# Self-attention scores in row tiles of 32, the causal mask written into PSUM early, first loads in another order, and three weight rests moved from VectorE to GpSimd

## The chip, the cores and the metric

The program runs on the eight cores of one Trainium2 chip. Each core computes one row of the batch and nothing crosses between cores. The time is device microseconds of the slowest core; lower is better. Engines are called PE (TensorE), DVE (VectorE), ACT (ScalarE), POOL (GpSimd) and SP (SyncE, which only issues DMAs here).

## The reference

Two decoder layers on x (100 tokens x 256 per core), each of them a self attention, a cross attention over a context of 361 rows x 192, and a mixture of experts:

```python
x = x + _L0_attn_ref(_layernorm(x), ...)     # 16 heads of 16, no bias, no mask
x = x + _L0_xattn_ref(_layernorm(x), ...)    # 16 heads, masked context
x = x + _L0_ffn_ref(_layernorm(x), ...)      # 16 experts, 4 of them per token, and a shared one
x = x + _L1_attn_ref(_layernorm(x), ...)     # 16 heads of 16, biases, causal, output projection
x = x + _L1_xattn_ref(_layernorm(x), ...)    # one head of 256, biases
x = x + _L1_ffn_ref(_layernorm(x), ...)      # 8 experts, 2 of them per token
```

The self attention, which the change touches in both layers, is

```python
scores = jnp.einsum('bhtd,bhsd->bhts', q, k) / jnp.sqrt(HD)     # HD = 16
scores = jnp.where(causal, scores, -jnp.inf)                    # layer 1 only
attn = jnp.einsum('bhts,bhsd->bhtd', jax.nn.softmax(scores), v)
```

## The kernel before

Every engine has one instruction stream, written out by hand; the engines meet in semaphores. The order of instructions on an engine is the order of the code, so a wait holds everything that is written behind it on its engine.

**Start.** SP issues the loads of x, the context, its weights, the mask and then the weight chunks of the first FFN; ACT issues wqkv, ident, hmask and causal. PE runs eight matmuls on zeros (`keep_warm(8, 0)`, L1090), waits for `ident`, turns the normalized x (L1009) and projects it (L1019).

**Self attention (`self_attention(s)`, s is the layer).** Four projections give keys and queries for heads 0 to 7 (m = 0) and 8 to 15 (m = 1), with 128 rows of 8 heads x 16. A score matmul contracts all 128 rows, so the keys of one head stand alone in a column block of `kst` whose other rows are zero: `kst` is 128 x 16 heads x 100. DVE makes the half for m = 0 (L706, L708: two instructions of 128x400), ACT copies the second keys out of PSUM (`k1`, L466, L468) and POOL makes the half for m = 1 (L357, two of 128x400). PE then does four score matmuls of 128 x 400 columns (L1051), in layer 1 each behind a matmul that puts the causal mask into the bank (L1050). DVE takes the maximum and subtracts (L715, L717), ACT takes the exponential (L478), PE turns (L1059), ACT copies (L482), PE multiplies with V (L1066).

**Weights.** All FFN weights are split into a rounded part and a rest so that three fast matmuls give an exact enough product (L1227, L1228, L1229). ACT rounds (`round_weights`, L457), POOL subtracts (`rests`, L371). POOL also computes the inverse deviation of every layer norm (`inverse_deviation`, L346) between such pieces, so the norm waits for a piece that has begun. DVE makes some rests of layer 1 (L687): those of the list `DVE_STAGE2`, between its own work in the first FFN (L956 to L959), and later ones.

**Layer 1's first matmuls.** Ahead of the layer norm 3, PE computes `query_keys(0)` (L1295) and a row `bqkx` x keys (L1301), which ACT copies into `rowX` (L614); the row is added to cross-attention scores much later (L1324).

## Time and profile before

| | before |
|---|---|
| median of 3 runs | 156.88 us (156.33 to 157.0) |
| the profiled execution | 155.69 us |
| its span, first to last instruction, on its slowest core (6) | 153.9 us |
| spans of cores 0 to 7 | 153.5, 152.1, 153.8, 151.0, 153.3, 152.1, 153.9, 151.0 |
| busy share of the span: PE, DVE, ACT, POOL | 90%, 55%, 61%, 69% |
| HBM traffic | 26.8 MB read |

A busy share says how long an engine had an instruction in hand, averaged over stages with different limits. The chain of waits says which work stood last at each point; it goes through PE for 59% of the span and through DMA for 21%. "Idle before <- releaser" behind a row gives the time the engine stood still before it and what let it go.

### The profile page before, as it was taken

How to read it: one execution, taken by the hardware profiler on the slowest of the kernel's cores; microseconds unless marked ns; L12 is line 12 of the kernel's file. 1: busy time of each engine (PE TensorE's matmuls, PEld its weight loads, DVE VectorE, ACT ScalarE, POOL GpSimd, SP SyncE). 2: the span in 40 equal slices, each digit the busy share in tenths (PEclk: the TensorE clock that was granted, in tenths of full speed). 3: DMA queues.
4: the chain of work that ended last, by engine and by line, in shares of the span. 5: the costliest groups of instructions: out<-in, count | busy, mean ns of one | idle time of the engine just before them, and what ended most of it. 6: DMA issues, size and time to landing. Idle time of an engine off the chain costs nothing.

```text
span 153.9 us, 2714 instructions; the slowest of 8 cores (151.0 to 153.9 us)
## 1 busy us (share of the span) xinstructions
PE 138.3 (90%) x934; PEld 110.7 (72%) x938; DVE 85.4 (55%) x231; ACT 94.6 (61%) x204; POOL 106.1 (69%) x100
## 2 busy tenths in 40 slices
PE   6199999999997998989999878999999699989992
PEld 2086685856864676856685544799999599979992
DVE  0425728699864646996751625534434489735231
ACT  2112676599997598967866572453554999754230
POOL 1306126699849999809999572999087699999800
PEclk9956999999999999999999999999999999999999
DMA  4896725999951999989300000004699999800000
GB/s 97 234 269 201 299 77 139 318 260 295 313 179 32 332 328 355 353 299 403 156 4 0 0 0 0 4 0 122 227 357 305 322 312 317 298 0 0 0 4 27
DMA packets 6429, 27.84 MB, mean 181 GB/s; under 512 B 1692, under 2 KB 3024, under 8 KB 4496
## 3 DMA queue, kind: packets, MB, share of 16 engines
q1 hardware_dynamic: 5874, 26.77, 52.4%
q10 hardware_dynamic: 542, 0.90, 2.4%
q8 instruction: 8, 0.13, 0.3%
q14 instruction: 5, 0.04, 0.1%
HBM read 26.82 MB, written 0.10 MB: 175 GB/s over the span
## 4 chain that ended last, share of the span: by engine, by line
PE 59%; DMA 21%; DVE 9%; issue 4%; ACT 3%; POOL 0%; ACTq 0%; SPq 0%; DVEq 0%
DMA w_raw<-ffn_in 17%; PE ps L1227 8%; PE ps L1228 7%; PE ps L1229 7%; DMA ident<-ident_in 4%; PE ps L1051 4%; PE ps L1019 4%; PE ps L1066 3%; PE ps L1165 3%; PE ps L1059 2%; PE ps L1004 2%; PE ps L1185 2%; PE ps L1295 2%; PE ps L1009 2%; PE ps L1257 2%
## 5 line engine op out<-in xcount | busy, mean ns | idle before, releaser
L371 POOL TENSOR_TENSOR w_rest<-w_raw,w_rounded 128x512 fp32r<-128x512 f32 (+2 forms) x55 | 88.5, 1641 | 13.5 <-ACT w_rounded L457 13.3
L457 ACT ACTIVATE w_rounded<-w_raw 128x704 fp32r<-128x704 f32 (+2 forms) x64 | 44.6, 744 | 8.6 <-DMA w_raw<-ffn_in 8.6
L1227 PE MATMUL ps<-w_rounded,xh 128*100 128x352 f32 (+1 forms) x76 | 25.6, 336 | 0.0
L1228 PE MATMUL ps<-w_rest,xh 128*100 128x352 f32 (+1 forms) x76 | 25.4, 334 | 0.0
L1229 PE MATMUL ps<-w_rounded,xl 128*100 128x352 f32 (+1 forms) x76 | 25.3, 333 | 0.0
L1227 PE MATMUL ps<-w_rounded,hiddenTh 128*100 128x256 f32 x56 | 17.0, 303 | 3.1 <-DVE hiddenTl L946 3.1
L936 DVE SCALAR_TENSOR_TENSOR hidden<-sg,comb,ps 100x352 f32<-100x352 f32 x16 | 9.3, 578 | 15.0 <-PE ps L1229 9.8
L1228 PE MATMUL ps<-w_rest,hiddenTh 128*100 128x256 f32 x56 | 15.8, 281 | 0.0
L1229 PE MATMUL ps<-w_rounded,hiddenTl 128*100 128x256 f32 x56 | 15.6, 279 | 0.0
L687 DVE TENSOR_TENSOR w_rest<-w_raw,w_rounded 128x704 fp32r<-128x704 f32 (+1 forms) x11 | 14.3, 1309 | 0.0
L346 POOL TENSOR_TENSOR rstd<-veps,mhalf 100x1 f32<-100x1 f32 x6 | 3.3, 554 | 15.7 <-DVE veps L661 15.7
L946 DVE TENSOR_TENSOR hiddenTl<-ps,hiddenTh 128x300 fp32r<-128x300 f32 (+2 forms) x19 | 8.8, 462 | 9.5 <-ACT hiddenTh L562 9.2
L1229 PEld LDWEIGHTS ps<-w_rounded,xl 128*100 128x100 f32 x76 | 12.5, 164 | 0.8
L1228 PEld LDWEIGHTS ps<-w_rest,xh 128*100 128x100 f32 x76 | 12.5, 165 | 0.7
L1227 PEld LDWEIGHTS ps<-w_rounded,xh 128*100 128x100 f32 x76 | 12.5, 164 | 0.7
L553 ACT ACTIVATE sg<-ps 100x352 f32<-100x352 f32 (+1 forms) x17 | 8.0, 468 | 7.9 <-PE ps L1229 7.9
L1227 PEld LDWEIGHTS ps<-w_rounded,hiddenTh 128*100 128x100 f32 x56 | 9.2, 164 | 4.0 <-DVE hiddenTl L946 3.9
L562 ACT ACTIVATE hiddenTh<-ps 128x300 fp32r<-128x300 f32 (+2 forms) x19 | 7.8, 409 | 5.3 <-PE ps L1257 5.3
L1004 PE MATMUL ps<-idle 128*128 128x512 bf16 x29 | 9.7, 451 | 1.3 <-DVE idle L753 1.2
L527 ACT ACTIVATE pX<-pX,mx 100x361 f32<-100x361 f32 x16 | 9.5, 598 | 0.5 <-DVE mx L784 0.5
L1228 PEld LDWEIGHTS ps<-w_rest,hiddenTh 128*100 128x100 f32 x56 | 9.3, 166 | 0.0
L1229 PEld LDWEIGHTS ps<-w_rounded,hiddenTl 128*100 128x100 f32 x56 | 9.2, 165 | 0.0
(182 smaller groups left out, 260.4 us busy)
## 6 DMA issues: line engine op xcount, KB each, us to landing
w_raw<-ffn_in SPq DMA_DIRECT2D x12, 1088.0 KB, 8.0
w_raw<-ffn_in SPq DMA_DIRECT2D x3, 1536.0 KB, 9.4
w_raw<-ffn_in SPq DMA_DIRECT2D x4, 960.0 KB, 6.9
wqkv<-wqkv_in ACTq DMA_DIRECT2D x1, 768.0 KB, 6.4
wqkv<-wqkv_in SPq DMA_DIRECT2D x1, 768.0 KB
wq<-wq_in SPq DMA_DIRECT2D x1, 512.0 KB
wo<-wo_in SPq DMA_DIRECT2D x1, 512.0 KB
wkv<-wkv_in SPq DMA_DIRECT2D x1, 384.0 KB, 9.3
```

Source lines behind the costliest of these rows:

```text
L371: pool.tensor_tensor(rest[f][s][:, cols], raw[f][s][:, cols], rounded[f][s][:, cols].bitcast(F32), ALU.subtract).then_inc(weights[f].rest_ ...
L457: act.activation(rounded[f][s][:, cols], raw[f][s][:, cols], ACT.Copy).then_inc(weights[f].rounded, 1)
L527: act.activation(pX[:, h % RING, 0:S], pX[:, h % RING, 0:S], ACT.Exp, scale=-1.0, bias=mx[:, h:h + 1], accum_out=sm[:, h:h + 1]).then_inc( ...
L553: act.activation(gate if f == 0 and c > 0 else sg[c % len(sg)][:, 0:F.W], gate, ACT.Silu).then_inc(q.silu, 1)
L562: act.activation(hiddenTh[c % 2][:, 0:n, :], ps[:, turned_bank(f, c), 0:n * T], ACT.Copy).then_inc(q.hT, 1)
L687: dve.tensor_tensor(rest[1][s][:, cols], raw[1][s][:, cols], rounded[1][s][:, cols].bitcast(F32), ALU.subtract) \
L936: dve.scalar_tensor_tensor(h, sg[c % len(sg)][:, 0:F.W], comb[:, e:e + 1], up, ALU.mult, ALU.mult) \
L946: dve.tensor_tensor(hiddenTl[c % 2][:, 0:n, :], ps[:, turned_bank(f, c), 0:n * T].rearrange("p (b t) -> p b t", b=n), hiddenTh[c % 2][:, 0 ...
L1004: pe.matmul(ps[:, bank, :], idle[:, 0:128], idle[:], start=True, stop=True)
L1227: pe.matmul(out, lh, rh, start=start, stop=False)
L1228: pe.matmul(out, lh, rl, start=False, stop=False)
L1229: return pe.matmul(out, ll, rh, start=False, stop=stop)
```

## The change

The self-attention scores now contract 32 rows, two heads at a time. `kst` is 128 x 2 (m) x 2 x 100: in each strip of 32 rows the keys of the even head stand in the first block and those of the odd head in the second, cut out with a mask `parity` that one small DVE instruction makes out of `hmask`. Eight matmuls of 32 rows x 200 columns go to banks 0 to 3, one bank per strip. ACT's copy of the second keys and POOL's staging are gone. The projections stand in banks 4 to 7, and two scores pairs come ahead of the fourth projection. In layer 1 the causal mask is written into the four banks ahead of `query_keys(0)`; the row of `bqkx` and its copy `rowX` stand behind the attention. The matmuls on zeros inside the attentions are left out, and there are thirteen instead of eight at the start. SP loads ident and hmask right behind x and waits for x before it issues the rest. The list `DVE_STAGE2` is gone and POOL makes those rests. One turn of reciprocals and two projections at the end of layer 0's cross attention have other places.

```diff
+        PROJECTED = (4, 5, 6, 7)
+        CONTEXT_KEY_BANKS = (4, 0)
+        CONTEXT_VALUE_BANKS = (1, 2, 3)
...
             sp.dma_start(x[:], x_in).then_inc(ld.x, 16)
+            sp.dma_start(ident[:], ident_in).then_inc(ld.ident, 16)
+            sp.dma_start(hmask[:], hmask_in).then_inc(ld.hmask, 16)
+            sp.wait_ge(ld.x, 16)
             sp.dma_start(ctx[:, :, 0:S], ctx_in).then_inc(ld.kv0, 16)
...
             sp.dma_start(mask[:], mask_in.partition_broadcast(T)).then_inc(ld.x0, 16)
+            sp.dma_start(causal[:], causal_in).then_inc(ld.const, 16)
...
-            stage_keys(0)
...
-            rests(0, own[0][9:11])
+            rests(0, own[0][9:10])
             inverse_deviation(2)
-            rests(0, own[0][11:])
-            rests(1, own[1][:4])
+            rests(0, own[0][10:])
+            rests(1, own[1][:6])
             inverse_deviation(3)
-            rests(1, own[1][4:6])
-            stage_keys(1)
+            rests(1, own[1][6:8])
...
             act.dma_start(wqkv0[:], wqkv0_in).then_inc(ld.w0, 16)
-            act.dma_start(ident[:], ident_in).then_inc(ld.ident, 16)
-            act.dma_start(hmask[:], hmask_in).then_inc(ld.hmask, 16)
-            act.dma_start(causal[:], causal_in).then_inc(ld.const, 16)
...
             turned_x(3)
-            x1_query_keys(1)
             round_weights(1, 2)
             act.wait_ge(scaled.biases, 1)
             self_attention(1)
+            x1_query_keys(1)
             round_weights(1, 1)
...
-                    dve.wait_ge(a.s_mm, g + 1)
-                    dve.tensor_reduce(mx[:, heads], sc, AX, ALU.max).then_inc(a.mx, 1)
+                    dve.wait_ge(a.s_mm, 2 * g + 2)
+                    dve.tensor_reduce(highest, sc, AX, ALU.max).then_inc(a.mx, 1)
...
-                    turned_rest(1)
-                    for c, j in DVE_STAGE2[:1]:
-                        weight_rest(c, j)
                     turned_rest(2)
-                    for c, j in DVE_STAGE2[1:]:
-                        weight_rest(c, j)
...
+                def scores(m, pair):
+                    pe.wait_ge(a.staged, m + 1)
                     pe.wait_ge(a.q_evac, m + 1)
...
+                    if m == 1:
+                        pe.wait_ge(a.sub, pair + 1)
+                    for i in (2 * pair, 2 * pair + 1):
+                        rows = slice(32 * i, 32 * i + 32)
+                        pe.matmul(ps[0:T, i, 2 * T * m:2 * T * m + 2 * T], qT[rows, m, :], kst[rows, m].rearrange("p two t -> p (two t)"),
+                                  start=s == 0, stop=True, skip_group_check=True).then_inc(a.s_mm, 1)
...
+                for u in range(3):
+                    projection(u)
+                scores(0, 0)
+                scores(0, 1)
+                projection(3)
                 for k in range(KD):
                     last = pe.matmul(ps[0:T, 4, 0:D], xnT[:, k, :], w[:, k, 2 * D:3 * D], start=k == 0, stop=k == KD - 1)
                 last.then_inc(a.v_mm, 1)
-                scores(2)
+                scores(1, 0)
                 turn(0)
-                scores(3)
+                scores(1, 1)
+                pe.wait_ge(a.v_evac, 1)
...
-            keep_warm(8, 0)
+            keep_warm(13, 0)
...
-                if h in (H - 3, H - 2):
-                    x0_project(h - (H - 3))
+            x0_project(1)
             x0_values(GROUPS - 1)
...
+            pe.wait_ge(pool_made.causal, 2)
+            for bank in range(BANKS):
+                pe.matmul(ps[0:T, bank, 0:HG * T], identR[:], causalR[:].rearrange("p h t -> p (h t)"), start=True, stop=True)
...
+            query_keys(0, 4)
+
+            layer_norm(3)
+            keep_warm(2, 5)
+            turned_x(3)
+            self_attention(1, [lambda: None, lambda: None, lambda: None, lambda: None])
+            a = att[1]
 
             for k in range(KD):
                 last = pe.matmul(ps[0:1, 3, 0:S], bqkx[:, 0, k:k + 1], kX[:, k, :], start=k == 0, stop=k == KD - 1)
             last.then_inc(x1.m_mm, 1)
-            self_attention(1, [lambda: None, lambda: keep_warm(1, 1), lambda: keep_warm(1, 1), lambda: keep_warm(1, 1)])
-            a = att[1]
-
-            keep_warm(3, 1)
```

PE's order at the start of layer 0's self attention, before (`wqkv_81` is the weight of the projections and of V, `P` the exponentials, `idle` the zeros):

```order
L1004 MATMUL ps<-idle 128x512 x8
L1009 MATMUL ps<-ident,xn 128x100 x2
L1004 MATMUL ps<-idle 128x512 x2
L1019 MATMUL ps<-xnT,wqkv_81 128x100 x8
L1051 MATMUL ps<-kst,qT 100x400 x2
L1074 MATMUL ps<-wqkv_81,xnT 100x256 x2
L1051 MATMUL ps<-kst,qT 100x400
L1059 MATMUL ps<-ident,P 100x100 x4
L1051 MATMUL ps<-kst,qT 100x400
```

and now:

```order
L992 MATMUL ps<-idle 128x512 x13
L997 MATMUL ps<-ident,xn 128x100 x2
L992 MATMUL ps<-idle 128x512 x2
L1007 MATMUL ps<-xnT,wqkv_80 128x100 x6
L1038 MATMUL ps<-kst,qT 100x200 x4
L1007 MATMUL ps<-xnT,wqkv_80 128x100 x2
L1062 MATMUL ps<-wqkv_80,xnT 100x256 x2
L1038 MATMUL ps<-kst,qT 100x200 x2
L1046 MATMUL ps<-ident,P 100x100 x4
L1038 MATMUL ps<-kst,qT 100x200 x2
```

The scores of the first eight heads moved ahead of the last projection, which is the query of the second eight, and each 400-column matmul became two of 200 columns on 32 rows.

ACT's order in layer 1's self attention, before (`rowX` is the copied row, `w_rounded` the rounding of weights, `pT` the turned exponentials):

```order
L447 ACTIVATE xnT<-ps 128x100
L614 ACTIVATE rowX<-ps 1x361
L457 ACTIVATE w_rounded_78<-w_raw_72 128x768
L457 ACTIVATE w_rounded_79<-w_raw_73 128x704
L473 ACTIVATE qT<-ps,bqk 128x100
L468 ACTIVATE k_50<-ps,bqk 128x100
L473 ACTIVATE qT<-ps,bqk 128x100
L457 ACTIVATE w_rounded_79<-w_raw_73 128x704
L457 ACTIVATE w_rounded_79<-w_raw_73 128x512
L457 ACTIVATE w_rounded_79<-w_raw_73 128x704
L478 ACTIVATE P<-P 100x400 x2
```

and now, to the same place, with what stands behind the attention:

```order
L439 ACTIVATE xnT<-ps 128x100
L449 ACTIVATE w_rounded_77<-w_raw_71 128x768
L449 ACTIVATE w_rounded_78<-w_raw_72 128x704
L459 ACTIVATE qT<-ps,bqk 128x100 x2
L449 ACTIVATE w_rounded_78<-w_raw_72 128x704
L449 ACTIVATE w_rounded_78<-w_raw_72 128x512
L449 ACTIVATE w_rounded_78<-w_raw_72 128x704
L464 ACTIVATE P<-P 100x400 x2
...
L468 ACTIVATE pT<-ps 100x400 x2
L600 ACTIVATE rowX<-ps 1x361
L449 ACTIVATE w_rounded_78<-w_raw_72 128x704
L617 ACTIVATE attnT<-ps 128x200
```

The copy of the keys is gone; the second query copy, with three roundings behind it and the first exponential behind those, now waits for the last projection; `rowX` and one rounding stand between the last `pT` and `attnT`.

POOL's order from layer norm 2 to layer norm 3, before (`rstd` is the inverse deviation, `w_rest` a rest of weights):

```order
L371 TENSOR_TENSOR w_rest_74<-w_raw_71,w_rounded_77 128x512 x2
L346 TENSOR_TENSOR rstd<-veps,mhalf 100x1
L371 TENSOR_TENSOR w_rest_74<-w_raw_71,w_rounded_77 128x512 x7
L371 TENSOR_TENSOR w_rest_75<-w_raw_72,w_rounded_78 128x704 x2
L371 TENSOR_TENSOR w_rest_75<-w_raw_72,w_rounded_78 128x512
L371 TENSOR_TENSOR w_rest_75<-w_raw_72,w_rounded_78 128x704
L346 TENSOR_TENSOR rstd<-veps,mhalf 100x1
```

and now:

```order
L368 TENSOR_TENSOR w_rest_73<-w_raw_70,w_rounded_76 128x512
L352 TENSOR_TENSOR rstd<-veps,mhalf 100x1
L368 TENSOR_TENSOR w_rest_73<-w_raw_70,w_rounded_76 128x512 x8
L368 TENSOR_TENSOR w_rest_74<-w_raw_71,w_rounded_77 128x704 x2
L368 TENSOR_TENSOR w_rest_74<-w_raw_71,w_rounded_77 128x512
L368 TENSOR_TENSOR w_rest_74<-w_raw_71,w_rounded_77 128x704 x2
L368 TENSOR_TENSOR w_rest_74<-w_raw_71,w_rounded_77 128x768
L352 TENSOR_TENSOR rstd<-veps,mhalf 100x1
```

One rest of 512 columns moved behind layer norm 2's inverse deviation, and two more rests of layer 1, of 704 and 768 columns, stand ahead of that of layer norm 3.

## Rows read from the trace of the kernel before

**Rows 1.** the page: busy us, share of the span, instructions

```profile
PE 138.3 (90%) x934; PEld 110.7 (72%) x938; DVE 85.4 (55%) x231; ACT 94.6 (61%) x204; POOL 106.1 (69%) x100
```

**Rows 2.** cores: span and mean granted TensorE clock

```profile
core 6: 153.9 us, clock 0.978
core 7: 151.0 us, clock 0.989
```

**Rows 3.** waits, core 6, 0 to 26 us: us in total, times, longest

```profile
DVE stats L657 <- DMA x<-x_in: 4.2, 1, 4.2
...
PE ps L1009 <- DMA ident<-ident_in: 3.2, 1, 3.2
...
DVE kst L706 <- DMA hmask<-hmask_in: 2.4, 1, 2.4
```

**Rows 4.** windows of 4 us, core 6: busy us by engine, granted clock, DMA share, GB/s

```profile
8.00:12.00 4.00, 4.00 (x19) 3.58 (x17) 1.32 (x3) 0.76 (x3) 0.04 (x1) 0.50 0.95 285
...
16.00:20.00 4.00, 4.00 (x32) 3.08 (x30) 2.46 (x6) 2.95 (x7) 0.50 (x1) 1.00 0.63 268
```

**Rows 5.** DMA traffic of core 6, 0 to 20 us

```profile
DMA packets 1510, 4.32 MB, mean 216 GB/s; under 512 B 483, under 2 KB 903, under 8 KB 1383
```

**Rows 6.** groups on PE, core 6, 7 to 16.5 us: busy us, mean ns

```profile
L1019 PE MATMUL ps<-xnT,wqkv 128*128 128x100 f32 x16 | 3.6, 418 | 0.0
```

**Rows 7.** the same stretch on core 7

```profile
L1019 PE MATMUL ps<-xnT,wqkv 128*128 128x100 f32 x16 | 2.0, 278 | 0.0
...
L1009 PE MATMUL ps<-ident,xn 100*128 100x100 f32 x2 | 0.4, 276 | 2.0 <-DMA ident<-ident_in 2.0
```

**Rows 8.** timeline of ACT, core 7: start us, us, operation

```profile
17.74 2.17 ACT L457 ACTIVATE w_rounded<-w_raw 128x512 fp32r<-128x512 f32 x4
```

**Rows 9.** the same view on core 6

```profile
21.49 2.17 ACT L457 ACTIVATE w_rounded<-w_raw 128x512 fp32r<-128x512 f32 x4
...
26.26 0.25 ACT L447 ACTIVATE xnT<-ps 128x100 f32<-128x100 f32 x1 [0.25 <-PE ps L1009]
```

**Rows 10.** timeline, core 6, in and behind layer 0's cross attention

```profile
37.66 0.72 PE L1185 MATMUL ps<-pXT,vS 128*32 128x100 f32 x24
...
45.63 1.19 PE L1193 MATMUL ps<-wo,oT 128*100 128x256 f32 x4
```

**Rows 11.** timeline of DVE, core 6, end of layer 0's expert FFN

```profile
63.35 2.23 DVE L687 TENSOR_TENSOR w_rest<-w_raw,w_rounded 128x704 fp32r<-128x704 f32 x1
...
67.81 0.42 DVE L972 TENSOR_TENSOR x<-x,ps 100x256 f32<-100x256 f32 x1
```

**Rows 12.** waits, core 6, 47 to 68 us

```profile
ACT w_rounded L457 <- DMA w_raw<-ffn_in: 1.9, 2, 1.1
...
PE ps L1227 <- DVE hiddenTl L946: 1.0, 1, 1.0
```

**Rows 13.** timeline of POOL, core 6

```profile
49.84 15.00 POOL L371 TENSOR_TENSOR w_rest<-w_raw,w_rounded 128x512 fp32r<-128x512 f32 x11
69.18 0.55 POOL L346 TENSOR_TENSOR rstd<-veps,mhalf 100x1 f32<-100x1 f32 x1 [4.35 <-DVE veps L661]
...
111.71 3.35 POOL L371 TENSOR_TENSOR w_rest<-w_raw,w_rounded 128x704 fp32r<-128x704 f32 x2 [3.84 <-ACT w_rounded L457]
```

**Rows 14.** timeline, core 6, layer 1's self attention

```profile
73.42 1.98 ACT L457 ACTIVATE w_rounded<-w_raw 128x704 fp32r<-128x704 f32 x3
...
75.30 0.52 ACT L478 ACTIVATE P<-P 100x400 f32<-100x400 f32 x1
...
82.09 0.26 DVE L739 RECIPROCAL rinv<-ps 100x16 f32<-100x16 f32 x1 [3.08 <-PE ps L1066]
...
83.29 0.34 ACT L631 ACTIVATE attnT<-ps 128x200 f32<-128x200 f32 x1 [1.52 <-PE ps L1312]
```

**Rows 15.** chain of waits, core 6: start us, us, what

```profile
68.98 1.31 PE ps L1301 x4
...
73.14 0.20 PE ps L1050
```

120 lines of the change are left out of this document (49 added, 71 removed).

## The prediction, made before the changed kernel was run

> **What bounds the kernel now.** I read the page's busy shares first: PE is in hand for 90% of the span [rows 1], so only a stretch in which PE waits, or works at a low clock, can give time back. The cores differ by 2.9 us, core 6 at 153.9 and core 7 at 151.0 [rows 2]; the time is that of the slowest, so gains count on cores like 6. The list of waits of the first 26 us shows three loads waited for: x (4.2 us, DVE), ident (3.2 us, PE) and hmask (2.4 us, DVE) [rows 3]. The windows show core 6's clock granted at 0.50, the lower of its two levels, from 8 to 12 us, behind that wait, and at 1.00 from 16 on [rows 4]: the sixteen projection records take 3.6 us there [rows 6] and 2.0 us on core 7 [rows 7]. Behind the attention ACT rounds four pieces of chunk 0 of the FFN weights, from 17.74 on core 7 [rows 8] and from 21.49 on core 6 [rows 9], with no idle before them: the chunk had landed. Then PE waits for DVE at the end of the first FFN, for POOL and DVE in the norms, and the long stretch behind them, the second FFN, is filled by PE.
>
> **Start and layer 0's attention (forecast -1.8 us).** ident and hmask come with x, so the 3.2 us and 2.4 us waits go, as far as x itself doesn't replace them. Thirteen instead of eight matmuls on zeros bridge to x, so the clock may stay up: 1.6 us in the projections alone (3.6 - 2.0). The staging falls from two 128x400 pieces to one 128x200, and both POOL's staging and the copy of k1 go. Core 7 had the high clock, yet PE waited 2.0 us for ident [rows 7] and the staging was the long one; a core with all of it would come to the rounding some 1.3 us ahead of core 7's 17.74, at about 16.4 (estimate: part of the ident wait goes over to x, the staging and the scores give the rest). That is 5.1 us ahead of core 6. But the gain can't be passed on: chunk 0 must have landed. The first loads up to chunk 0 sum up, from the sizes in the program, to 4,227 KiB, 4.33 MB (wqkv 768, x 100, ident 64, hmask 6, causal 39, mask 35, context 271, wkv 384, wq 512, wo 512, chunk 0 1536), and core 6 had moved 4.32 MB at 20 us [rows 5]. So chunk 0 lands there at about 20.0. The bytes are the same after the change; SP's wait for x puts off the issue of all but four of them, while wqkv's 768 KiB still keep the queues at work. I take 0.5 us for it; from below nothing (the queues are full anyhow), from above the 2.0 us that a gap in issue of that length would cost. ACT then starts to round at 20.5, a gain of 1.0 us, and the part behind it shortens too: before, turned_x(1) came 4.77 us behind the rounding (21.49 to 26.26 [rows 9]), held by the norm of x, which is now done early; by ACT's own pieces and PE's between them it takes about 3.95 (estimate: rounding 2.17, two key and two value copies of 0.4 to 0.5 with PE's waits of 0.2 to 0.5 between). Together -1.0 - 0.8 = -1.8 us. Ends: +0.4 (landing 2.0 us late, and the 0.8 lost with it to the slower queues), and -5.1 where the chunk is there in time.
>
> **Do the row tiles run side by side?** Each pair stands in other rows and another bank. The nearest row is the tiled matmuls of the cross attention: twelve matmuls, 24 records, of 32 columns in 0.72 us [rows 10], 0.06 each, against 0.125 for each of the 128-row projection records on core 7 [rows 7], and 128-row matmuls stand before and behind them. Side by side, four score matmuls of 200 columns cost about what two of 400 did at half width, 0.67 us; one after another, 1.33. I take side by side; the other end costs 0.7 us per attention. In layer 0 the wait for chunk 0 hides that. The page "TensorEngine Tiling (Array Packing)" of the Trainium skill, section Key Properties, says that a change of tiling mode drains TensorE, which speaks against this change, for six changes of mode now stand in each attention; with a drain of the order of one projection record each, 0.13 us, that would be 0.8 us per attention, and the row that bears on it, 0.72 us for 24 records with 128-row work on both sides, leaves little room for a drain of that size.
>
> **End of layer 0's cross attention (+0.3).** One projection, before in front of the last values, now runs behind them in PE's order: a record of the four-record group is 1.19 / 4 = 0.3 us [rows 10]. From 0 (the reciprocal was late anyhow) to +0.6.
>
> **First FFN and norm 3 (-1.1).** The DVE rest of 2.23 us ahead of the last hiddenTl [rows 11] goes, and with it PE's wait of 1.0 us [rows 12]. The dev-2 step is a 512-column rest earlier, 1.3 us; but ACT waits 1.9 us for chunks there [rows 12], so that gain is mostly absorbed: nothing taken. The rests must be made by POOL. Its block from 49.84 had eleven in 15.00 us, 1.36 each, and it then stood idle 4.35 us before norm 3 [rows 13]. Now the block begins 1.3 us earlier with one more 512-column piece (1.3) and two wide ones, 1.7 each (3.35 / 2 [rows 13]): it ends at 64.84 + 3.4 = 68.2, where norm 3 wants POOL at 69.18 - 1.0 - (up to 1.0 more) = 67.2 to 68.2. POOL becomes level with DVE: any gain beyond about 1.0 is lost. Norm 3's turning on PE stood behind the row bqkx, 1.31 us [rows 15]; four mask matmuls of 0.20 [rows 15] take its place, so PE gives up 0.5 and is no bound. Sum -1.1; ends 0 and -2.8 (if POOL's pieces run faster once DVE no longer reads the same memory beside them).
>
> **Layer 1's attention (+0.4).** In: the scores come ahead of the fourth projection, 0.6 us sooner. But ACT's second query copy waits for that projection, and three roundings of 1.98 us stand behind it and before the first exponential: they started at 73.42 [rows 14] and will at about 74.4. The exponential moves from 75.30 to 76.3, +1.0; then ACT's eight steps of 0.5 run without a gap, ending 80.4, and the values end 1.0 us ahead of 82.09 [rows 14], since the later scores and staging no longer hold DVE. Behind: the row bqkx (1.31 [rows 15]), its copy rowX (some 0.4, as attnT's 0.34 [rows 14]) and a rounding (1.98 / 3 = 0.7) now stand between the last pT and attnT, which ends at about 84.0 against 83.29 + 0.34 = 83.63: +0.4. Ends: -1.0 (PE takes the row early, in a gap of the attention's end) and +1.6 (tiles one after another).
>
> **Second FFN (0).** One more rest, 1.7 us, on POOL, which stood idle 3.84 us at 111.71 [rows 13]; PE fills the stretch. If that idle were gone, it would cost up to 1.7.
>
> **Sum.** -1.8 + 0.3 - 1.1 + 0.4 + 0 = -2.2 us against the profiled execution's 155.69 us, of which 1.8 lie around the span: 153.5. That execution is 1.2 us below the median of 156.88, so for the median I forecast 156.88 - 2.2 = 154.7 us. This family, with sums from -1 to -4, has its own range of 152.9 to 155.9 and a chance of 0.50.
>
> **The rivals.**
> - The chunk is in time (0.16). The queues carry more than I think early on; for it, 285 GB/s from 8 to 12 us against a mean of 216 [rows 4, 5]. Then the start gives 4 to 5 us: -2.2 - 2.7 = -4.9, 152.0 us. Against it: 4.33 MB at even 250 GB/s are 17.3 us, and SP starts later.
> - The chunk is late (0.15). SP's wait opens a gap, chunk 0 and wq come 1.5 to 2 us later, and the start gains nothing: -0.4 in all, 156.5 us. No measurable change; 0.5% of the median, 0.8 us, is about what can be told here from none.
> - The clock falls in layer 1's attention (0.13): the slower case. All matmuls on zeros in and behind it are gone, seven in number, while PE now has gaps of 0.5 to 1.2 us between turns and values, and in front of attnT. Behind the 3.2 us wait for ident the clock was at 0.50 for 4 us [rows 3, 4], and the projections took 1.8 times as long [rows 6, 7]. If from 77 us on PE works at 1.2 GHz, then values, the row (1.31 [rows 15]), the output projection, the next query_keys of four records like the row's and the value matmuls, 5 to 6 us of PE work on the path, nearly double: +4.5 on average, so 156.88 - 2.2 + 4.5 = 159.2 us. It decides from the point where about 3 us of path work run at the lower level. Against it: shorter waits of about 1 us in the FFN [rows 12] left the granted clock of the core at 0.978 overall [rows 2].
> - The tiles take turns or drain (0.06): +0.8 in layer 1, 155.5 us.
>
> **Numbers.** 154.7 us, of the likeliest case. Faster by over 0.5% (below 156.1): 0.50 less a little at its edge, 0.16, 0.06 and a part of the late chunk: 0.73. Same: 0.14. Slower: 0.13. The range 151.3 to 157.4 leaves out the clock case and the far edge of the first rival.
>
> **What would show it.** Right: PE's wait for ident gone, the projections at 2.0 us on core 6, ACT idle for the FFN's chunk ahead of its first rounding, POOL's idle before norm 3 near zero, the first exponential of layer 1 later than the first subtraction by over 1 us, with a wait on PE's last projection behind the three roundings. Wrong: no DMA wait there (first rival), a wait of over 4 us (second), a granted clock of 0.5 between 75 and 88 us (third), score records that start one after another, 0.33 us apart (fourth).

## The result and the profile after

The changed kernel is slower: 164.73 us, median of 4 runs (161.55 to 166.24), against 156.94 for the kernel before; the ratio is 1.035, with a 95% interval from 1.026 to 1.044. The prediction said 154.7 us, range 151.3 to 157.4. The ratio leaves disturbed runs out, which is why it is smaller than the quotient of the medians. The profiled execution took 161.55 us.

The page of its slowest core, 7: busy us by engine, then the granted clock and the DMA share in 40 slices of 4 us:

```profile
PE 144.7 (91%) x951; PEld 115.5 (72%) x951; DVE 81.5 (51%) x229; ACT 94.1 (59%) x202; POOL 108.0 (68%) x99
...
PEclk9999996999999999956855999999999999999999
DMA  5698796798229998992000000000699999800000
```

PE is in hand for 144.7 us, 6.4 more than before [rows 1], with less work to do. The clock row says why: in slices 18 to 22, about 68 to 88 us, it reads 5, 6, 8, 5, 5. All cores are affected, as the spans and mean clocks show; the slowest is now core 7, which with core 3 was the fastest before [rows 2]:

```profile
core 6: 157.0 us, clock 0.954
core 7: 159.8 us, clock 0.936
```

Five stages are cut at the instructions with which DVE adds to x: the ends of layer 0's attention (A), its cross attention (B), its FFN (C), layer 1's attention (D) and the end (E). For each kernel, the shortest and longest time of the eight cores, and the median:

| kernel, profiled run | to A | A to B | B to C | C to D | D to E |
|---|---|---|---|---|---|
| before | 19.6-23.8 (22.1) | 23.5-24.1 (23.5) | 20.8-21.5 (21.0) | 17.1-18.3 (17.1) | 64.5-66.4 (65.4) |
| changed | 18.8-21.8 (19.2) | 24.8-30.0 (28.0) | 17.9-19.0 (18.2) | 21.6-26.7 (23.9) | 64.6-66.5 (64.9) |

So two stages gained 2.9 and 2.8 us (medians), and two lost 4.5 and 6.8. The loss has its places: behind layer 0's attention, and in layer 1's.

**Stage A to B.** The attention now ends early and ACT waits for chunk 0, 1.7 to 5.3 us on the eight cores. ACT of the changed kernel, core 1:

```profile
22.61 2.19 ACT L449 ACTIVATE w_rounded<-w_raw 128x512 fp32r<-128x512 f32 x4 [5.27 <-DMA w_raw<-ffn_in]
```

It is the rounding of [rows 8, 9], which had no wait. SP's DMA issues of core 1 in the changed kernel, and under them the issue of chunk 0 before:

```profile
4.78 0.70 SPq L289 DMA_DIRECT2D ctx<-ctx_in  x1
...
8.09 0.75 SPq L300 DMA_DIRECT2D w_raw<-ffn_in  x1
```

```profile
4.39 0.43 SPq L294 DMA_DIRECT2D w_raw<-ffn_in  x1
```

The weight chunk is issued 3.7 us later: SP stands still for about 2.8 us until x has landed, and three more small loads are issued ahead of it. Behind ACT's wait PE starves, and the granted clock falls for some us between 15 and 35 us on seven of the eight cores. The wait is not the whole cause of that. On cores 0, 2, 4 and 6 the clock fell at about 18 to 20 us, while PE was still in hand without a gap. Windows of core 0 (span, PE's busy time first, the clock third from the end):

```profile
16.00:18.00 2.00, 2.00 (x25) 1.95 (x23) 0.53 (x1) 1.13 (x3) 0.94 (x8) 1.00 1.04 418
18.00:20.00 2.00, 2.00 (x10) 1.47 (x10) 1.30 (x4) 0.00 (x0) 0.00 (x0) 0.62 0.61 184
20.00:22.00 2.00, 2.00 (x5) 1.27 (x5) 1.11 (x5) 1.37 (x3) 0.66 (x1) 0.50 0.23 53
```

PE did turnings and values there, with the matmuls on zeros between them left out by the change.

**Stage C to D.** POOL, then DVE, at norm 3 on core 7:

```profile
47.67 19.69 POOL L368 TENSOR_TENSOR w_rest<-w_raw,w_rounded 128x512 fp32r<-128x512 f32 x14
67.27 0.61 POOL L352 TENSOR_TENSOR rstd<-veps,mhalf 100x1 f32<-100x1 f32 x1
```

```profile
63.72 0.42 DVE L960 TENSOR_TENSOR x<-x,ps 100x256 f32<-100x256 f32 x1 [1.78 <-PE ps L1218]
...
67.91 0.61 DVE L657 TENSOR_SCALAR xn<-ps,rstd 100x128 f32<-100x128 f32 x2 [2.37 <-POOL rstd L352]
```

POOL's fourteen rests end at 67.27. DVE had given POOL its input at 65.0, finished its own part at 65.5 and then waits 2.37 us; before, POOL was 4.35 us early there [rows 13]. PE and ACT of the same core behind it, and windows of PE with the clock (the column behind POOL's):

```profile
68.32 0.69 PE L997 MATMUL ps<-ident,xn 100*128 100x100 f32 x2 [2.69 <-DVE xn L657]
...
77.15 0.55 PE L1046 MATMUL ps<-ident,P 100*100 100x100 f32 x4 [1.05 <-ACT P L464]
...
82.57 2.74 PE L1053 MATMUL ps<-V,pT 100*100 100x17 f32 x16
85.23 2.56 PE L1300 MATMUL ps<-kX,bqkx 128*1 128x361 f32 x4
```

```profile
74.45 0.34 ACT L459 ACTIVATE qT<-ps,bqk 128x100 f32<-128x100 f32 x1 [2.49 <-PE ps L1007]
74.70 1.98 ACT L449 ACTIVATE w_rounded<-w_raw 128x704 fp32r<-128x704 f32 x3
76.58 0.95 ACT L464 ACTIVATE P<-P 100x400 f32<-100x400 f32 x2
```

```profile
68.00:72.00 4.00, 3.68 (x16) 3.17 (x16) 1.21 (x4) 2.01 (x4) 4.00 (x4) 0.51 0.98 331
...
76.00:80.00 4.00, 2.95 (x23) 2.46 (x22) 2.34 (x5) 3.45 (x7) 4.00 (x3) 0.79 0.00 0
80.00:84.00 4.00, 4.00 (x27) 4.00 (x27) 0.00 (x0) 1.05 (x3) 2.02 (x3) 0.50 0.00 0
84.00:88.00 4.00, 4.00 (x14) 1.81 (x15) 0.68 (x2) 0.17 (x1) 0.00 (x0) 0.50 0.00 0
```

PE stood still 2.69 us ahead of its turning, and 1.05 us again at 77.15 for the first exponential, which stands behind ACT's second query copy and three roundings. From 68 on the clock is at 0.5, comes back, and falls again at 79. The last values take 2.74 us for sixteen records, and the row bqkx 2.56 us against 1.31 [rows 15], both on the path.

### The profile page after: what moved, and what is told of

Same layout as the page of the kernel before. It is cut to its first block, busy times and chain, and to the rows that moved or that the text cites. A ratio compares the mean times of both kernels' runs of the same rounds, so it can differ in the third digit from the quotient of the medians.

```text
span 159.8 us, 2741 instructions; the slowest of 8 cores (155.2 to 159.8 us)
## 1 busy us (share of the span) xinstructions
PE 144.7 (91%) x951; PEld 115.5 (72%) x951; DVE 81.5 (51%) x229; ACT 94.1 (59%) x202; POOL 108.0 (68%) x99
## 4 chain that ended last, share of the span: by engine, by line
PE 47%; DMA 20%; POOL 13%; ACT 9%; DVE 4%; issue 3%; SPq 2%; ACTq 0%; DVEq 0%
DMA w_raw<-ffn_in 17%; POOL w_rest L368 12%; PE ps L1216 7%; PE ps L1217 7%; PE ps L1218 7%; PE ps L1007 4%; PE ps L1053 3%; ACT w_rounded L449 3%; DMA x<-x_in 3%; ACT pX L513 3%; PE ps L1153 2%; PE ps L1046 2%; PE ps L1300 2%; PE ps L1246 1%; PE ps L1181 1%
## 5 line engine op out<-in xcount | busy, mean ns | idle before, releaser
L368 POOL TENSOR_TENSOR w_rest<-w_raw,w_rounded 128x704 fp32r<-128x704 f32 (+2 forms) x58 | 93.6, 1657 | 10.0 <-ACT w_rounded L449 9.9
L1216 PE MATMUL ps<-w_rounded,xh 128*100 128x352 f32 (+1 forms) x76 | 25.7, 338 | 0.0
L352 POOL TENSOR_TENSOR rstd<-veps,mhalf 100x1 f32<-100x1 f32 x6 | 3.4, 564 | 18.3 <-DVE veps L647 18.3
L992 PE MATMUL ps<-idle 128*128 128x512 bf16 x30 | 10.8, 510 | 1.2 <-DVE idle L740 1.2
L673 DVE TENSOR_TENSOR w_rest<-w_raw,w_rounded 128x704 fp32r<-128x704 f32 x8 | 10.0, 1255 | 0.0
```

The costliest lines, as they stand in the source:

```text
L368: pool.tensor_tensor(rest[f][s][:, cols], raw[f][s][:, cols], rounded[f][s][:, cols].bitcast(F32), ALU.subtract).then_inc(weights[f].rest_ ...
L673: dve.tensor_tensor(rest[1][s][:, cols], raw[1][s][:, cols], rounded[1][s][:, cols].bitcast(F32), ALU.subtract) \
L992: pe.matmul(ps[:, bank, :], idle[:, 0:128], idle[:], start=True, stop=True)
L1216: pe.matmul(out, lh, rh, start=start, stop=False)
```

## Experiments

All times are medians; ratios are against the kernel before on the same chip, with their 95% interval where the runs gave one. Stage times are those of the profiled run.

The theories: A, the clock falls in layer 1's attention for want of the matmuls on zeros; B, it falls for PE's wait for POOL ahead of norm 3; C, for PE's wait for ACT ahead of the first turning; D, ACT held by chunk 0 starves PE in the start; E, the gaps of layer 1 act together; F, the order of the big loads bounds the start; G, the row tiles themselves cost the clock. "None given" stands where the runs gave no interval.

**1. Fill the gaps one at a time, and take the fillers from the kernel before.** Four kernels: the changed one with three matmuls on zeros in layer 1's attention (a_kw1), with VectorE's early rests put back (a_dve), with both (a_both), and the one before without its six matmuls on zeros there (b_nokw1).

```diff
 a_kw1:
-            self_attention(1, [lambda: None, lambda: None, lambda: None, lambda: None])
+            self_attention(1, [lambda: None, lambda: keep_warm(1, 4), lambda: keep_warm(1, 4), lambda: keep_warm(1, 4)])
```

> The changed kernel with three matmuls on zeros put back into layer 1's self attention (one behind the values of groups 0, 1 and 2). Theory A (the fallen clock in layer 1's attention is the largest loss, and it falls because PE has gaps there): the granted clock between 75 and 90 us goes back to 1.0 on the cores that do not wait long for GpSimd ahead of norm 3, the stretch from the end of the first FFN to the end of the attention falls from about 22 to 26.7 us to about 19, and the time falls from 161.5 to 157 to 159. Theory B (the gap ahead of norm 3, where PE waits for GpSimd, makes the clock fall, and it stays low): the clock stays at 0.5 there and the time at 161 to 162.

> The changed kernel with the list of VectorE's three early weight rests put back and GpSimd's pieces as before. Theory B: GpSimd no longer keeps norm 3 waiting (2.4 us on core 7), PE's gap there is gone, the clock stays up and layer 1's attention falls by 5 us or more: 155 to 157. Theory A: the wait of 2.4 us goes, but the first FFN gets its 2 us back, and the clock still falls between 75 and 90 us: 160 to 162.

> Both of these together. Theory A and B agree on a clock of 1.0 from 70 to 90 us here; what is then left of the loss belongs to the start, where ACT waits 1.7 to 5.3 us for chunk 0 and the clock falls from 17 to 29 us. If that start costs what its milestones show (x behind layer 0's cross attention 0.6 to 4 us later than before), the time is 156 to 159; if it costs nothing, 153 to 154.

> The kernel before, with only the six matmuls on zeros in and behind layer 1's self attention left out. Theory A: the clock falls to 0.5 between 77 and 88 us and the time rises by 2 to 5 us, to 159 to 162. Theory B: PE's gaps there are short enough, the clock stays at 1.0 and the time is 156.5 to 157.5.

| kernel | us | ratio | to A | A to B | B to C | C to D |
|---|---|---|---|---|---|---|
| a_kw1 | 165.9 | none given | 19.7 | 29.0 | 18.3 | 19.6-28.6 (21.9) |
| a_dve | 164.4 | 1.050 (1.033-1.066) | 19.8 | 27.9 | 20.5 | 18.1-22.4 (21.5) |
| a_both | 166.0 | 1.049 (1.032-1.065) | 19.9 | 27.9 | 20.5 | 18.5-24.2 (24.2) |
| b_nokw1 | 159.7 | 1.018 (1.006-1.031) | 21.6 | 23.5 | 21.1 | 17.3-19.1 (18.4) |

Neither theory A nor B alone holds: no single repair saved the stage. The matmuls on zeros, called fillers from here on, matter by 1.8% in the kernel before, whose clock then fell for some us between 79 and 92 us on all eight cores. But put back into the changed kernel they did not suffice, even with POOL's wait gone. Left in all three was PE's wait of about 1.4 us ahead of the first turning. The result is not the same in every run, though: e_tiles (section 4) has a_both's code from layer 0's cross attention on, and there the stage took 18.5 us on five of the eight cores, against one of eight in a_both. a_dve also shows what DVE's rests cost: B to C is 20.5 us with them and 18.2 without.

**2. ACT's order, and three undoings of the start.** ACT's three roundings between the query copies (c_act1); ACT's first roundings behind its other work (c_round); no wait of SP for x (c_wait); the old first loads (c_loads).

```diff
 c_act1:
                 for m in range(KD):
+                    if s == 1 and m == 1:
+                        round_weights(1, 3)
                     act.wait_ge(a.qk_mm, 2 * m + 2)
...
-                if s == 1:
-                    round_weights(1, 3)
 c_round:
-            round_weights(0, 4)
...
             turned_x(1)
-            round_weights(0, 1)
+            round_weights(0, 5)
 c_wait:
-            sp.wait_ge(ld.x, 16)
```

> The changed kernel with ACT's three roundings in layer 1's attention put between its two query copies, so that the first exponential no longer stands behind them and PE's last projection. Theory C (PE's wait of 1.4 us ahead of the first turning, for that exponential, is what makes the clock fall in the attention): that wait goes, the granted clock stays at 1.0 from 75 to 90 us on cores without a long wait for GpSimd, and the stretch from the end of the first FFN to the end of the attention falls from 21.6 to 24 us to 18 to 19. Theory A (the missing matmuls on zeros, gaps in the attention's second half): the wait shrinks but the clock still falls, and the stretch stays over 21 us.

> The changed kernel with ACT's first four weight roundings of layer 0 moved behind its copies of keys, values and of the turned x, and GpSimd's first rest behind the inverse deviation. Theory D (ACT, held for chunk 0, holds all that stands behind it, PE starves and its clock falls): PE starts the cross attention's queries 2 to 4 us earlier, the clock from 17 to 30 us stays up or falls briefly, the stretch between the two attentions' ends (25.8 to 30 us) falls to 23 to 25, and the time falls by 3 us or more. Rival: the queries' weights are late as well, and the stretch stays.

> The changed kernel without SP's wait for x; the order of its loads is the same. If that wait delays chunk 0, it lands 1 to 2 us earlier and ACT's wait for it falls from 1.7 to 5.3 us to 0.5 to 3.5; x itself lands up to 1.5 us later. If not, ACT's first rounding starts at 20 to 23 us as before, and the time is that of the changed kernel, 161 to 165.

> The changed kernel with the first loads issued as in the kernel before (ident, hmask and causal by ACT, no wait of SP). PE waits for ident again up to 7.3 us. If the reordering delays chunk 0, ACT's first rounding starts at 19 to 21 us here. The attention then ends 1 to 3 us later than in the changed kernel and ACT's wait shrinks to 0 to 2 us. If the end of the cross attention moves by less than 1 us either way, the reordering is worth nothing on the clock of the chip's slowest core.

| kernel | us | ratio | to A | A to B | C to D |
|---|---|---|---|---|---|
| c_act1 | 165.4 | none given | 19.7 | 28.4 | 19.8-24.5 (23.2) |
| c_round | 163.8 | 1.035 (1.025-1.045) | 20.0 | 27.0 | 19.2-28.5 (23.0) |
| c_wait | 163.9 | 1.030 (1.021-1.040) | 19.7 | 28.6 | 21.7-28.5 (25.8) |
| c_loads | 169.1 | none given | 19.1-29.4 (20.9) | 25.2 | 19.3-27.4 (23.1) |

None helps by itself. Theory C fell with c_act1, theory D with c_round. Without the wait ahead of the first turning the stage still took 19.8 to 24.5 us in c_act1. In c_round ACT no longer holds the others up, and PE waits for something else; the list of waits of its core 1, 17 to 48 us:

```profile
PE ps L1134 <- DMA kS<-kTh: 3.9, 1, 3.9
...
ACT w_rounded L448 <- DMA w_raw<-ffn_in: 2.0, 1, 2.0
```

These are the stacked keys, small transfers behind the big ones. c_wait bears on the wait of SP. It issued chunk 0 at 6.2 to 6.9 us, where the changed kernel had 7.6 to 10.2, and ACT still began to round only at 18.6 to 23.2 us, against 20.0 to 22.8. c_loads issued it at 4.16 on core 1, as early as the kernel before, and ACT of that core waited longer than any core of the changed kernel:

```profile
23.07 2.19 ACT L448 ACTIVATE w_rounded<-w_raw 128x512 fp32r<-128x512 f32 x4 [5.69 <-DMA w_raw<-ffn_in]
```

So the late issue alone does not explain the late chunk. It lands at times that differ by some us between the cores of one run, whatever the order of the loads.

In c_loads one core's attention ended only at 29.4 us, with the clock at 0.5 for 20 us, from 12 to 32: worse than any core of the kernel before, with the loads of before. That pointed to the attention itself.

**3. Close all gaps of layer 1 together; the parts alone on the kernel before.** d_l1 has POOL's norm 3 two pieces earlier, ACT's roundings as in c_act1, three matmuls on zeros ahead of the first turning and one behind each of three groups of values. d_l1s also mends the start. b_loads and b_pool put only the new loads, and only the moved rests, on the kernel before.

```diff
 d_l1, beside the edits of a_kw1 and c_act1:
-            rests(1, own[1][:6])
+            rests(1, own[1][:4])
             inverse_deviation(3)
-            rests(1, own[1][6:8])
+            rests(1, own[1][4:8])
...
                 scores(1, 0)
+                if s == 1:
+                    keep_warm(3, 7)
                 turn(0)
```

> The changed kernel with all of PE's gaps around layer 1's attention closed together: GpSimd takes norm 3's inverse deviation two pieces earlier (no VectorE rests), ACT's three roundings stand between the query copies, three matmuls on zeros ahead of the first turning and one behind the values of groups 0, 1 and 2. Theory E (no single gap makes the clock fall; together with the wait for GpSimd they do): the clock stays at 1.0 from 68 to 90 us on nearly every core, the stretch from the end of the first FFN to the end of the attention falls from 21.4 to 26.7 us to 17.5 to 18.5, and the time to 157 to 160, with the start's losses left. If the row tiles themselves lower the clock, it still falls to 0.5 from 80 us on and the stretch stays over 21 us.

> As d_l1, and in the start SP does not wait for x, the output weight of layer 0's cross attention is loaded behind chunk 0, chunk 1 is issued behind the second stacking of keys instead of between the two, and matmuls on zeros stand in the second half of layer 0's attention and ahead of norm 1. Theory F (the start's gain is lost because 5.9 MB of loads and chunk 1 stand ahead of the stacked keys): PE no longer waits for the stacked keys, the cross attention ends at 43 to 46 us instead of 45.5 to 49, and the time is 152 to 156. Rival: the DMA's traffic bounds the start whatever its order, and the time equals d_l1's within 1 us.

> The kernel before with only the new order of first loads, SP's wait for x and thirteen matmuls on zeros. If the order delays chunk 0 by the 3.7 us by which SP issues it later, ACT waits for it here too, 0 to 3 us ahead of its first rounding, and the gain of the earlier ident and hmask (1 to 2 us at the attention's end, more where the clock had fallen) is lost: 156 to 158. If only the bytes count, the time falls by 1 to 2 us.

> The kernel before with only the three weight rests moved to GpSimd. The first FFN shortens by 1.5 to 2.5 us (21 to 18.5 to 19.5) and GpSimd then keeps norm 3 waiting 1 to 2.5 us. Theory E: PE's gap there makes the clock fall on some cores, and the time rises by 1 to 4 us. Rival (my forecast's step): GpSimd is only level with VectorE, and the time falls by about 1 us, to 155 to 156.

| kernel | us | ratio | to A | A to B | B to C | C to D |
|---|---|---|---|---|---|---|
| d_l1 | 157.4 | 1.001 (0.995-1.006) | 19.3-28.4 (20.2) | 26.2 | 18.3 | 17.7-17.7 (17.7) |
| d_l1s | 160.4 | none given | 18.7-30.3 (19.8) | 24.6 | 17.9-25.8 (18.1) | 17.7-17.7 (17.7) |
| b_loads | 158.3 | 1.019 (1.009-1.029) | 20.8 | 24.3 | 21.0 | 17.1 |
| b_pool | 156.5 | 0.997 (0.992-1.003) | 21.4 | 23.5 | 18.4 | 17.3-21.0 (18.8) |

d_l1 settles stage C to D. Its PE and its DVE, core 0:

```profile
72.27 0.82 PE L992 MATMUL ps<-idle 128*128 128x512 bf16 x3
72.92 0.51 PE L1046 MATMUL ps<-ident,P 100*100 100x100 f32 x4
...
77.54 0.80 PE L1053 MATMUL ps<-V,pT 100*100 100x17 f32 x8
78.27 1.38 PE L1302 MATMUL ps<-kX,bqkx 128*1 128x361 f32 x4
```

```profile
64.59 0.42 DVE L960 TENSOR_TENSOR x<-x,ps 100x256 f32<-100x256 f32 x1 [1.75 <-PE ps L1220]
...
82.31 0.42 DVE L737 TENSOR_TENSOR x<-x,ps 100x256 f32<-100x256 f32 x1 [3.21 <-PE ps L1312]
```

The values take 0.80 us and the row 1.38, and from 64.59 to 82.31 it is 17.72 us, the same within 0.05 us on all eight cores, at a clock of 1.0. Theory E holds: the gaps together made the clock fall. The stage was 17.7 to 17.8 us on all 32 cores of the four kernels with these edits (d_l1, d_l1s, e_warm, e_wo), and closing the gaps takes the time from 164.7 to 157.4 us, in ratios from 1.035 to 1.001. The edits add matmuls as well as close gaps (three ahead of the first turning), so the two are not told apart. b_pool shows the piece of POOL alone; its DVE at the end of the FFN and POOL's norm 3, core 0:

```profile
63.97 0.42 DVE L972 TENSOR_TENSOR x<-x,ps 100x256 f32<-100x256 f32 x1 [1.76 <-PE ps L1229]
```

```profile
67.53 0.63 POOL L346 TENSOR_TENSOR rstd<-veps,mhalf 100x1 f32<-100x1 f32 x1
```


The FFN gives 2.6 us; POOL's inverse deviation starts 3.56 us behind DVE's addition, where it took 1.37 before [rows 11, 13], and stage C to D takes 1.7 us back (medians). b_loads shows that the new order of loads costs in the kernel before too (1.9%): ACT waited up to 3.9 us for chunk 0 there. In d_l1s the start's edits helped five cores to A to B of 24.5 to 24.6 us, but moving chunk 1 cost core 1 an FFN of 25.8 us, where ACT waited 9.1 us for weights, so theory F is half right, and its remedy was not.

**4. The row tiles by themselves.** One core each of a_dve, c_loads and d_l1 had its first attention end at 28 to 29 us, in d_l1s one at 30.3, and none did before. e_tiles takes everything but the tiles back, as far as that goes: old loads, eight matmuls at the start, DVE's rests, fillers in both attentions. e_warm is d_l1 with ten full-width matmuls on zeros in and behind layer 0's attention (its expectation says eleven). e_wo is e_warm with one weight loaded behind chunk 0. e_bpool is the kernel before with the rests moved, but norm 3 ahead of the added ones. f_tilesw is e_tiles with full-width matmuls beside the tiles.

```diff
 f_tilesw, against e_tiles:
                 scores(0, 1)
+                if s == 0:
+                    keep_warm(2, 7)
                 projection(3)
...
                 scores(1, 0)
+                keep_warm(2 + s, 7)
                 turn(0)
...
             x0_context_values(2)
+            keep_warm(4, 2)
             layer_norm(1)
 e_bpool, against the kernel before:
-        DVE_STAGE2 = [(2, 0), (2, 1), (2, 2)]
+        DVE_STAGE2 = []
...
-            rests(0, own[0][9:11])
+            rests(0, own[0][9:10])
             inverse_deviation(2)
-            rests(0, own[0][11:])
+            rests(0, own[0][10:])
...
-            rests(1, own[1][12:14])
+            rests(1, own[1][12:16])
             inverse_deviation(5)
-            rests(1, own[1][14:])
+            rests(1, own[1][16:])
```

> Row tiles alone, as far as they go by themselves: the changed kernel with the old first loads and eight matmuls at the start, VectorE's early rests, and the matmuls on zeros inside both attentions put back. Left of the change: tiles, the early mask, the row bqkx and rowX behind the attention, the end of the cross attention. Theory G (32-row scores give the array less work than the 128-row ones, so that a fallen clock returns later, and falls sooner, even with PE never idle): on cores where the clock falls at 6 to 9 us it stays at 0.5 until 20 us or later, where before it returned by 15, and the time is 160 to 168. If the tiles are neutral and only the gaps and loads cost, it is within 1.5 us of the kernel before.

> d_l1 with eleven matmuls on zeros put into layer 0's attention: two behind the first scores, two ahead of the first turning, one behind the values of groups 1 and 2 each, four ahead of norm 1. Theory G: full-width work stands in for what the tiles took away, so a clock that fell at 6 to 9 us is back by 16 us and none is low from 17 to 30 us; the slowest core's attention ends by 24 us instead of 28.4, and the time is 153 to 156 against d_l1's 157.4. If the low clock of the start has another cause (ACT's wait for chunk 0 alone), the time stays at 157 within 1 us.

> e_warm with the 512 KiB of layer 0's output weight loaded behind chunk 0 instead of ahead of it. If chunk 0's landing bounds the start, it lands 2 us earlier (512 KiB at 250 GB/s), ACT's wait falls by that and the cross attention ends 1 to 2 us sooner: 1 to 2 us under e_warm. If the stacked keys behind chunk 1 bound it, the difference is under 0.5 us.

> The kernel before with the three early rests taken off VectorE, but GpSimd's norm 3 ahead of the two added pieces, which stand between norms 4 and 5 instead. The first FFN shortens from 21 to 18.5 to 19.5 us, as in the kernel with the rests simply moved, and nothing waits for GpSimd at norm 3, so the stretch behind it stays at 17.1 to 17.4: 154.5 to 155.5 us. If the second FFN waits for the pieces that are made later, 156 to 158.

> e_tiles with matmuls on zeros of full width put beside the row tiles and nothing else: in layer 0 two behind the first scores, two ahead of the first turning and four ahead of norm 1, in layer 1 three ahead of the first turning. Theory G (the tiles' small work is why a fallen clock does not come back, PE being in hand all the time either way): cores whose clock falls at 6 to 9 us have it back by 16 to 18 us instead of 32, their attention ends by 25 us instead of 28 to 30, and the time falls from 166 to 157 to 160. If the low clock is a matter of the chip's state in those runs, the falls last as long as in e_tiles and the time stays over 162.

| kernel | us | ratio | to A | A to B | B to C | C to D |
|---|---|---|---|---|---|---|
| e_tiles | 166.3 | none given | 21.9-30.2 (25.7) | 24.9 | 20.5 | 18.5-24.3 (18.5) |
| f_tilesw | 159.5 | 1.012 (1.004-1.020) | 21.1-24.9 (23.1) | 24.1 | 20.5 | 18.5-23.0 (18.5) |
| e_warm | 156.9 | 1.005 (1.000-1.010) | 19.8-20.9 (20.4) | 26.5 | 18.3 | 17.7 |
| e_wo | 155.5 | 0.990 (0.984-0.996) | 19.8-22.7 (20.9) | 24.1-27.0 (24.1) | 18.3 | 17.7 |
| e_bpool | 154.0 | 0.990 (0.982-0.998) | 22.2 | 23.5 | 18.4 | 17.1 |

e_tiles is slower than the kernel before by 7 to 13 us: its four runs took 163.1 to 169.5, against a median of 156.4 for the kernel before on the same chip. The profiled execution took 168.9. Its PE on core 1, and windows of that core:

```profile
12.38 1.00 PE L1043 MATMUL ps<-kst,qT 32*100 32x200 f32 x8
...
16.13 0.99 PE L1043 MATMUL ps<-kst,qT 32*100 32x200 f32 x4
...
24.09 1.40 PE L1058 MATMUL ps<-V,pT 100*100 100x17 f32 x8
...
29.24 2.76 PE L1096 MATMUL ps<-ctx,wkv 96*128 96x362 f32 x4
```

```profile
12.00:16.00 4.00, 4.00 (x19) 2.47 (x17) 2.57 (x5) 0.93 (x3) 0.96 (x8) 0.50 0.63 184
16.00:20.00 4.00, 4.00 (x15) 2.11 (x15) 2.59 (x5) 1.24 (x3) 0.50 (x1) 0.50 0.65 266
20.00:24.00 4.00, 4.00 (x19) 3.17 (x18) 0.13 (x1) 1.26 (x3) 0.00 (x0) 0.50 0.02 4
24.00:28.00 4.00, 4.00 (x24) 3.64 (x23) 0.53 (x1) 2.02 (x5) 0.27 (x1) 0.50 0.32 77
```

PE has an instruction in hand for the whole 16 us, and the clock stays at 0.50. It had fallen while PE waited 4.0 us for ident, as on core 6 before [rows 3, 4], where it was back by 16 us. Here it was not back at 29.24, where four records take 2.76 us. Four of the eight cores are like this. Three others had the same slow first scores and yet got the clock back by about 16 us, with the same work. Core 2:

```profile
11.70 1.00 PE L1043 MATMUL ps<-kst,qT 32*100 32x200 f32 x8
...
16.75 0.58 PE L1043 MATMUL ps<-kst,qT 32*100 32x200 f32 x4
```

f_tilesw, core 6, started as badly:

```profile
12.15 1.00 PE L1043 MATMUL ps<-kst,qT 32*100 32x200 f32 x8
13.09 1.03 PE L997 MATMUL ps<-idle 128*128 128x512 bf16 x2
...
16.56 0.58 PE L1043 MATMUL ps<-kst,qT 32*100 32x200 f32 x4
17.08 0.61 PE L997 MATMUL ps<-idle 128*128 128x512 bf16 x2
...
23.94 1.46 PE L1099 MATMUL ps<-ctx,wkv 96*128 96x362 f32 x4
```

The first scores take 1.00 us, as in e_tiles, but the next four records, behind two full-width matmuls, V and others, 0.58, where core 1 of e_tiles took 0.99, and the keys 1.46. All eight cores ended their attention by 24.9 us, as expected by 25.

Theory G is supported, not shown. Counted over all profiled runs with row tiles, the first scores took 1.00 us or more on sixteen cores whose layer 0 had no full-width matmuls on zeros between scores and turnings: on eight the clock stayed low until after 24 us, on eight it came back by 17. With such matmuls (f_tilesw, e_wo) it was five cores, and all five were back by 17. On core 6 of f_tilesw the return, 8 us behind the end of PE's wait, came no earlier than on core 2 of e_tiles. And f_tilesw ran on another chip than e_tiles, so the rival that its expectation names, the state of the chip, is weakened (long falls appeared on four chips, always with tiles) but not excluded. What the runs show more plainly is what the two matmuls on zeros between the values of layer 0 do. In the nine kernels with tiles and without them, the keys behind the last values (four records, 1.46 us at the higher level) ran slower on 33 of the 69 cores whose last scores had still taken 0.58 us; in the five with them (d_l1s, e_tiles, f_tilesw, e_warm, e_wo), on none of 35. No run took these two matmuls out of the kernel before.

e_warm made the start even (19.8 to 20.9 on all cores) but left ACT's wait of up to 5.4 us for chunk 0. It gained nothing that can be told: its ratio is 1.005, d_l1's 1.001, with intervals that overlap. It was expected at 153 to 156 us and missed; what came is the branch in which the time stays at 157. This speaks against the long falls of the start as what sets d_l1's median. e_wo cut ACT's wait to 2.7 at most and gained 1.4 us, as expected. e_bpool took 154.0, a gain of 1.0% with an interval from 0.2 to 1.8%, a little below its expected 154.5 to 155.5: with norm 3 ahead of the added rests the FFN's gain is kept and stage C to D stays at 17.1.

**5. A version that beats both.** The attention of before, with e_bpool's rests, ident and hmask behind x without SP's wait, one weight behind chunk 0 and thirteen matmuls at the start. The cut shows what is added; the old places of these loads are gone.

```diff
 f_best, against e_bpool:
             sp.dma_start(x[:], x_in).then_inc(ld.x, 16)
+            sp.dma_start(ident[:], ident_in).then_inc(ld.ident, 16)
+            sp.dma_start(hmask[:], hmask_in).then_inc(ld.hmask, 16)
...
             load_chunk(0, 0)
+            sp.dma_start(wo0[:], wo0_in).then_inc(ld.r, 16)
...
-            keep_warm(8, 0)
+            keep_warm(13, 0)
```

> e_bpool (the kernel before with the rests on GpSimd and norm 3 ahead of them) with the first loads of the change but no wait of SP for x, the output weight of layer 0's cross attention behind chunk 0, and thirteen matmuls on zeros at the start. The attention is the one of before. If ident and hmask come with x, the attention ends by 20 to 22 us on every core and the time is 151.5 to 153.5. If x comes later for the shared queues, some cores wait longer and lose the clock, and the time is 154 to 156, no better than e_bpool's 154.0.

It took 151.9 us, ratio 0.972 (0.964 to 0.979). Stages: 20.3, 23.5, 18.9, 17.1, 64.8. The windows show no fall of the clock in the first 140 us on any core; spans and clocks of two:

```profile
core 0: 147.4 us, clock 1.000
...
core 2: 148.7 us, clock 1.000
```

ACT still waits for chunk 0 on four cores, 1.38 us at most; ACT of core 6:

```profile
20.26 2.19 ACT L457 ACTIVATE w_rounded<-w_raw 128x512 fp32r<-128x512 f32 x4 [1.38 <-DMA w_raw<-ffn_in]
```

## Why the prediction was wrong

**The step that failed is the weight on the clock.** My third rival described what happened, the clock falling in layer 1's attention, at 159.2 us, and got 0.13; the likeliest case had the clock up everywhere, and its sum took layer 1's attention at +0.4. My argument against it was that waits of about 1 us in the FFN had left the clock at 0.978 [rows 2, 12]. As I read it now, it took gaps between long stretches of full-width matmuls for gaps between small ones; no run compares the two kinds of gap directly. b_nokw1 shows that the fillers alone were worth 1.8%, and d_l1 that with all gaps closed the stage is 17.7 us, not 21.6 to 26.7. Its price was too low as well: I had 4.5 us, and the stage's median rose by 6.8, POOL's wait included.

**The start was mis-sized, and in sign.** Right: the waits for ident and hmask went, the attention ended 2.9 us earlier (median), and chunk 0 took the bound over, as forecast. Wrong: I had the chunk land at 20.0 on every core, plus 0.5 us for SP's wait, so that ACT would round from 20.5; it did so from 20.0 to 22.8. The sign of my second rival, a wait of over 4 us, stood on cores 1, 3 and 6. That rival blamed SP's wait, but c_wait took the wait out and the chunk came no earlier, and with the old loads it could land at 23.07 (c_loads, core 1). What sets the landing stays open. The clock was left out here too: on cores 1, 3 and 7 PE stood idle for 4.7, 4.3 and 2.0 us behind ACT's wait and the clock fell, and on cores 0, 2, 4 and 6 it fell before that wait reached PE, with the matmuls on zeros between the values gone. Stage A to B grew by 4.5 us, and the sum of both stages was +1.6 instead of -1.8. c_round shows a second bound behind the first, the stacked keys.

**Side by side: right.** On core 7 of the changed kernel the first scores, four tiles in eight records, stand between projections:

```profile
7.73 1.55 PE L1007 MATMUL ps<-xnT,wqkv 128*128 128x100 f32 x12
9.28 0.73 PE L1038 MATMUL ps<-kst,qT 32*100 32x200 f32 x8
9.93 0.69 PE L1007 MATMUL ps<-xnT,wqkv 128*128 128x100 f32 x4
```

0.73 us, my 0.67, and nothing idle on either side. One reading of mine was wrong: 24 records in 0.72 us [rows 10] are 0.03 us each, not 0.06, and those matmuls hold 128 rows x 32 columns, so they were a weaker likeness than I took them for. The timing leaves no room for a drain of 0.13 us per change of mode, so the rule of the Trainium skill on changes of tiling mode (the page "TensorEngine Tiling (Array Packing)", section Key Properties) costs nothing here that the trace shows. The tiles are faster, and yet f_tilesw, which has little of the change but them and more matmuls on zeros, is 1.2% slower than the kernel before. That the work they took from PE had kept the clock up is theory G, supported and not shown. The Trainium skill's page "TensorE: Matmul & The Clock Gate", section "HAM oscillation — how this bites in real kernels", describes a kernel whose waits for DMA between groups of matmuls let the clock fall, so that the next group starts slow. Cores 1, 3 and 7 agree, where the clock read 0.59 to 0.64 from 23 to 27 us, behind PE's wait; cores 0, 2, 4 and 6 and e_tiles go further, since there PE did not wait and the clock fell or stayed low.

**POOL at norm 3: the step stands, the size doesn't.** I had POOL level with DVE and the gain capped at 1.0. The FFN shortened by 2.8 us, not 1.0, so POOL was the bound by 2.4 us on core 7. b_pool, the part by itself, moved by 0.3%, inside its interval. The interaction with the clock was left out.

**Layer 1's attention at full clock: +0.4 forecast, +1.0 to +1.4 measured** (18.1 on the best core of a_dve, 18.5 on six cores of f_tilesw, which has fillers, against 17.1). The mechanism was the forecast one: on core 7 of the changed kernel the second query copy waited 2.49 us for PE's last projection, and the first exponential stood behind it and 1.98 us of roundings; with the roundings between the copies and the gaps closed (d_l1) the stage is 17.7.

**End of the cross attention: +0.3 forecast.** The stage is 24.1 on every core of f_tilesw, where nothing waits for chunk 0 but one core for 0.6 us, against 23.5: +0.6, of which four fillers may be a part; it was not isolated. The second FFN: 0, as forecast (medians 65.4 and 64.9).

Two things stay open. Why a fall lasts long on some cores and not on others of the same e_tiles run is not explained beyond what PE did. And how much of d_l1's gain belongs to each of its four edits was not separated. Two of them were tried alone and did little (a_kw1, c_act1); f_tilesw, without the move of ACT's roundings and with VectorE's rests in place of the earlier norm, had the stage at 18.5 or 18.6 us on six of eight cores.

## What to carry to other kernels

Where the granted clock falls when an engine gets less work, as it did here, taking work away can cost more than it saves: before PE work is removed, look at the granted clock of the stretch and at what stands on either side of each gap, and put filler back where the work was. A pass of moved loads and a pass of moved elementwise work should be priced by what is late next, POOL ahead of a norm or the first chunk here, and each tried alone: here the rests with the norm put ahead, the new order of loads without SP's wait and with one weight moved, and the five more matmuls at the start made the kernel 2.8% faster together, of which the rests alone gave 1.0%. The part that gave the change its name did not pay where it was tried nearly alone (e_tiles, f_tilesw).
